# Moving the second half's ranks, sort and first scatters ahead of the last quads and of the first batch's gathers of v

**Profiler page.** How to read it: one execution, slowest core, us unless ns; L and a number is a source line. 1 busy time by engine, 2 the same in 40 slices (tenths; PEclk the granted TensorE clock), 3 DMA queues, 4 the chain that set the end, 5 groups by cost and what they waited for, 6 DMA issues and landing times. The chain is left out here.

```text
span 2706.0 us, 60149 instructions
## 1 busy us (share of the span) xinstructions
PE 2466.1 (91%) x21320; PEld 1953.2 (72%) x21320; DVE 1829.6 (68%) x6175; ACT 1322.3 (49%) x2673; POOL 513.2 (19%) x696
## 2 busy tenths in 40 slices
PE   4999999999999999999998378899788988698998
PEld 3888888888878888888887255555456676587776
DVE  5676767676777677676765567877776537454677
ACT  3444544454445444454453256666565653354543
POOL 2000000000000000000000021101156515776451
PEclk9999999999999999999999689999899999899999
DMA  3000000000000000000000100000015673577421
GB/s 97 2 26 26 26 1 26 26 26 20 7 27 27 25 3 26 26 26 1 26 9 5 36 1 9 9 9 9 1 33 149 180 198 94 149 220 214 117 54 29
DMA packets 168143, 135.36 MB, mean 50 GB/s; under 512 B 18784, under 2 KB 157152, under 8 KB 166368
## 3 DMA queue, kind: packets, MB, share of 16 engines
q1 hardware_dynamic: 151600, 105.40, 13.6%
q0 software_dynamic: 12288, 25.19, 3.1%
q10 hardware_dynamic: 4016, 1.38, 0.2%
HBM read 91.80 MB, written 58.98 MB: 56 GB/s over the span
## 5 line engine op out<-in xcount | busy, mean ns | idle before, releaser
L723 PE MATMUL bank<-V,PT 128*128 128x65 f32 x2048 | 255.9, 278 | 0.0
L350 ACT ACTIVATE AOT<-bank 128x512 f32<-128x512 f32 x128 | 77.2, 603 | 359.7 <-PE bank L740 359.7
L1451 DVE TENSOR_REDUCE b_MX<-bank 128x1 f32<-128x512 f32 (+3 forms) x304 | 193.9, 656 | 79.6 <-PE bank L1592 40.8
L723 PEld LDWEIGHTS bank<-V,PT 128*128 128x128 f32 x2048 | 238.2, 191 | 8.8
L332 ACT ACTIVATE tmp<-bank 128x512 f32<-128x512 f32 x264 | 166.9, 655 | 139.9 <-PE bank L681 139.8
L1195 ACT ACTIVATE b_PTb<-bank,b_scal 128x512 f32<-128x512 f32 x288 | 185.8, 689 | 89.1 <-PE bank L1620 47.7
L1110 POOL DMA_INDIRECT b_G<-sorted_out,b_POS x192 | 182.3, 949 | 209.5 <-DMA sorted_out<-b_OB 132.4
L274 POOL TENSOR_TENSOR hlo<-hT,hhi 128x512 fp32r<-128x512 f32 x17 | 27.2, 1599 | 980.7 <-ACTq L323 980.7
L1100 POOL DMA_INDIRECT sorted_in<-b_Y,b_POS x192 | 184.9, 963 | 57.7 <-issue 57.1
L551 DVE TENSOR_TENSOR PT<-bank,mask 128x512 f32<-128x512 f32 x256 | 164.2, 683 | 12.4 <-PE bank L706 12.4
L1226 ACT ACTIVATE b_Pb<-bank,b_nb 128x512 f32<-128x512 f32 x128 | 86.8, 682 | 174.5 <-DVE b_nb L1513 174.5
(11 more groups left out here) (258 smaller groups left out, 6008.5 us busy)
## 6 DMA issues: line engine op xcount, KB each, us to landing
b_WB<-c_leaves SPq DMA_DIRECT2D x288, 97.0 KB
sorted_in<-c_zero SPq DMA_DIRECT2D x96, 192.0 KB, 3.4
b_XB<-sorted_in SPq DMA_DIRECT2D x72, 256.0 KB, 3.3
sorted_out<-b_OB SPq DMA_DIRECT2D x72, 256.0 KB
xl<-L_attn_x SPq DMA_DIRECT2D x17, 256.0 KB, 2.9
x_mid<-xo SPq DMA_DIRECT2D x17, 256.0 KB, 2.0
b_X<-x_mid SPq DMA_DIRECT2D x8, 512.0 KB, 4.2
out<-b_O SPq DMA_DIRECT2D x16, 256.0 KB, 2.7
```

Of the source, the lines that this page charges most:

```text
L723: ins = pe.matmul(ps[h][:, j * W:(j + 1) * W], PT[:, (2 * p + h) % 4, j, :], V[:, s % 2, 8 * half + 2 * j + h, :], start=False, stop=True, ...
L1451: freed(st, dve.tensor_reduce(mine[:, part, h:h + heads], ps, AX.X, ALU.max))
```

**Old kernel.**

- median of 3 runs: 2714.24 us (2711.71 to 2717.81)
- profiled execution: 2707.75 us, span 2706.0 us
- PE busy: 2466.1 us, 91%
- DVE busy: 1829.6 us, 68%
- ACT busy: 1322.3 us, 49%
- POOL busy: 513.2 us, 19%
- POOL gathers (L1110): 192 transfers, 949 ns each
- POOL scatters (L1100): 192 transfers, 963 ns each
- PE waits for a block of sorted tokens, 2000 us to the end: 32.5 us, 9 times, longest 16.7 us

**Task.**

```python
def _fff(x, node_w, node_b, w1, b1, w2, b2):
    xf = x.reshape(-1, D)
    cur = jnp.zeros((N,), jnp.int32)
    for _ in range(DEPTH):
        score = jnp.einsum('nd,nd->n', xf, node_w[cur]) + node_b[cur]
        cur = 2 * cur + 1 + (score >= 0).astype(jnp.int32)
    sel = jax.nn.one_hot(cur - N_NODES, N_LEAVES, dtype=xf.dtype)
    hidden = jax.nn.relu(jnp.einsum('nd,ldh->lnh', xf, w1) + b1[:, None, :]) * sel.T[:, :, None]
    return jnp.einsum('lnh,lho->no', hidden, w2) + sel @ b2
...
q, k, v = _fff(x, ...), _fff(x, ...), _fff(x, ...)
attn = softmax(einsum('bqd,bkd->bqk', q, k) * scale)
return einsum('bqk,bkd->bqd', attn, v)
```

**Patch.** The last batch's output projection, its normalization, its routing and ranks and the second half's totals (wo, yn, yT, nd, rk, ct) are put some ticks earlier. A new step "sd" at the tick of the third tree's last quad makes DVE finish the second half's sort; before, it was woven into the first four steps of the last attention. On POOL the second half's first 32 scatters come before the first batch's gather of v, and each later set of scatters comes one batch of gathers earlier.

```diff
-        at(base + 23, ("wo", b, 1))
-        at(base + 28, ("yn", b, 1))
-        at(base + 29, ("yT", b, 1))
-        at(base + 30, ("nd", b))
-        at(base + 35, ("rk", b))
+        at(base + (23 if b < NB - 1 else 22), ("wo", b, 1))
+        at(base + (28 if b < NB - 1 else 25), ("yn", b, 1))
+        at(base + (29 if b < NB - 1 else 25), ("yT", b, 1))
+        at(base + (30 if b < NB - 1 else 26), ("nd", b))
+        at(base + (35 if b < NB - 1 else 28), ("rk", b))
         if b % PER == PER - 1:
-            at(base + 37, ("ct", b // PER))
+            at(base + (37 if b < NB - 1 else 29), ("ct", b // PER))
+    at(len(SPAN) + 14, ("sd", HALVES - 1))
...
             scatter(0, 2, range(sent - 2 * TILES, TILES))
-            for k in range(NT):
+            for k in range(2):
                 gather(0, k)
+            scatter(1, 0, range(TILES))
+            gather(0, 2)
             full(pool, ("wo", NB - 1, 1))
             for b in range(1, NB):
                 for k in range(NT):
                     gather(b, k)
-                if b <= NT:
-                    scatter(1, b - 1, range(TILES))
+                if b < NT:
+                    scatter(1, b, range(TILES))
...
+                elif kind == "sd":
+                    finish("st", st[1])
...
                     _, J, a = st
-                    if J == 4 and a == 0:
-                        finish("st", HALVES - 1)
                     ps = full(dve, st)
```

More of the change, by code:

```diff
@@ L894, in phase_b @@
                 order.append(("pv", b, r))
-        elif st[0] not in ("nf", "hf", "qn", "pre", "xs", "yn"):
+        elif st[0] not in ("nf", "hf", "qn", "pre", "xs", "yn", "sd"):
             order.append(st)
```

**Outcome.** Run time went up by 1.2%.

The changed kernel takes 2748.88 us (median of 4 runs, 2745.89 to 2752.5) against 2716.01 us before. The ratio is 1.0124, 95% interval 1.0103 to 1.0144: slower by 33 us.

A forecast was written before the change was run, and what follows sets the result against it. POOL's queue of indirect transfers, one each 1.26 us, was taken to bound this stretch. Batch 3's transposes come 35 us late, less a 7 us wait that goes, leaving 28 us: 2741 us, range 2726 to 2752.

The forecast's parts named there:

- The scatters cannot use POOL's idle time: POOL's 41 us idle before 2251: scatters need the sort, ending near 2252, so the queue starts no earlier.
- 32 scatters and 8 gathers stand before the first product with v, about 2305 us; PE loses 42 us there: First product with v: 50 us of transfers plus 3 us landing put it at about 2305 instead of 2263.
- the term for the sort's end: DVE's sort after the copy for the last quad (2241 before): about 14 us of instructions, ending near 2252.
- The transposes for batch 3 need 168 transfers, 212 us, and land at 2467: Batch 3's transposes, before at 2432: 96 scatters and 72 gathers from 2252, plus landing, make them 35 us late.
- The 7 us wait after it goes: PE's 7.3 us wait for later scattered blocks around 2480 disappears, leaving 28 us of the 35 us delay.

**Why the prediction was right.**

**The main cause.** POOL issues its scatters and gathers in one queue, one each 1.26 us, and from the sort to the gathers of batch 3 that queue is never idle. The change put the gathers of v of batch 0 and all later ones behind 32 scatters more. PE needs the gathers first (before, it stood ready for the first product with v at 2259.6 us, 2263.12 less 3.57) and the scatters' results only 60 us later (it reached the first quad at 2319.9, 2336.62 less 16.69). So waits for gathered rows grew from 4.6 to 59.5 us while waits for scattered blocks fell from 26.9 to 4.0. With POOL's old order put back and all else of the change kept, the kernel took 2712.12 us, 0.9998 of before (0.9984 to 1.0012): the order of that queue is the whole loss.

**"The scatters cannot use POOL's idle time."** This held. The 41 us in which POOL idled before became 49 us of waiting for the sort. Even with the sort moved ahead of the last four quads the first scatter came only 9.6 us sooner, and the kernel was still at 1.0110 of before.

**"32 scatters and 8 gathers stand before the first product with v, about 2305 us; PE loses 42 us there."** The mechanism was right, the size short: the product came at 2313.22 us, 50 us later than before and not 42. That PE's wait, 43.5 us, looks like the forecast 42 is chance: PE itself reached this product only at 2269.75 us, 10 us later than before, after a wait of 4.7 us for softmax tiles that DVE took up at 2260.59, right after its sort. The missing 8 us are the term for the sort's end: 2252 was forecast, 2260.55 came. DVE's copy for the last quad and the first and last instruction of the sort behind it, then two of PE's waits, in the kernel after:

```profile
2245.53 0.69 DVE L1505 COPY b_XT<-bank 128x512 f32<-128x512 f32 x1 [2.99 <-PE bank L1694]
2246.13 0.18 DVE L1382 TENSOR_SCALAR b_srt<-b_srt 128x48 f32<-128x48 f32 x1
...
2260.37 0.18 DVE L1411 TENSOR_TENSOR b_POS<-b_PF,b_RANK 128x24 int32<-128x24 f32 x1
```

```profile
2221.43 1.11 PE L1661 MATMUL bank<-ident,b_Y 128*128 128x128 f32 x4 [4.42 <-ACT b_Y L1174]
...
2263.18 1.97 PE L1732 MATMUL bank<-ident,b_Pb 128*128 128x128 f32 x8 [4.70 <-ACT b_Pb L1229]
```

The sort's own length was right (2246.13 to 2260.55, 14.4 us for 14). Some 3 us were lost in the forecast's own sum: 14 us of sort behind a copy at 2241 end at 2255 and not at 2252. The other 5 us are the copy, at 2245.5 instead of 2240.5. About 2 us of these are the later start of the whole stretch in this trace. The rest goes with PE's wait of 4.4 us for the normalized rows of the last batch, which the quads had covered before and the earlier ticks laid bare; no run tested that this wait is the cause.

**"The transposes for batch 3 need 168 transfers, 212 us, and land at 2467."** The count held: from 2261.36 us to the end of the 168th transfer's slot at 2473.0 (2471.72 plus 1.26) it is 211.6 us, and PE ended its wait at 2476.5. It is 9 us later than forecast, as the queue started 9 us after the forecast 2252.

**"The 7 us wait after it goes."** This failed. At the last tree's first quads the waits for scattered blocks fell only from 7.3 to 4.0 us (3.2 and 0.8), though the scatters had been issued 70 us before. Another queue held these loads: SP starts them, in the order of its own program, behind the stores of the tree before (sorted_out), which wait for ACT, and with four loads of weights (c_leaves) after each. SP's timeline in the kernel after:

```profile
2504.51 10.61 SPq L1083 DMA_DIRECT2D sorted_out<-b_OB  x4
2515.17 0.50 SPq L1043 DMA_DIRECT2D b_XB<-sorted_in  x1
2516.57 2.33 SPq L1052 DMA_DIRECT2D b_WB<-c_leaves  x4
2518.95 0.42 SPq L1043 DMA_DIRECT2D b_XB<-sorted_in  x1
...
2521.93 0.42 SPq L1043 DMA_DIRECT2D b_XB<-sorted_in  x1
```

The second and third load were issued 3.5 and 4.2 us before PE started on them (2522.47 and 2526.11). PE's matmuls behind these waits were also slower: the granted clock from 2518.5 to 2533.7 us is 0.66, against 0.78 in the same stretch before (2474.5 to 2490.0). From the product with v ahead of these quads to the one behind them PE took 17.3 us (2516.42 to 2533.76), before 17.6 (2472.41 to 2490.03): 0.3 us came back, not 7.

**The sum.** 28 us were forecast (35 less 7; on 2714.24 that makes 2742, 1 us more than was written), 33 came (2748.88 against 2716.01). In the traces, counted from the gather of k of batch 0, the product with v behind batch 3's transposes comes 42.1 us later (2480.46 against 2436.43, less the 2.0 by which that gather itself came later; 35 were forecast, the rest is the late queue) and the end 41.5 us later, so that hardly anything of the 7 us came back. By the traces the forecast was thus some 13 us short, by the medians 5. One trace of each kernel carries several us either way and the medians are the measure, but that the number came so close owes something to chance; that the order of POOL's queue is the cause does not.

**Whether one local wait was the price.** It was not. With v of batch 0 gathered first again the kernel took 2743.09 us, 32.9 us more than the kernel before beside it, and the wait of 43 us turned into waits of 27.6 and 8.8 us at batch 1 and 7.6 and 7.1 us at batch 2. With only the first 32 scatters early it took 2732.45 us: the wait ahead of the first product stayed at 45.0 us and those at batch 2 went. The first set thus costs some 22 us (2732.45 against 2710.23 of the kernel before beside it), the later sets the rest.

**What to carry to other kernels.**

When one engine issues all indirect transfers and its timeline has no gap, a transfer can only be moved ahead by moving others back; compare, for each, when its consumer needs it. Here 40 us of scatters for a quad that PE reached at 2320 us went ahead of 10 us of gathers for a product that it reached at 2260. A wait of one engine is worth moving work for only into a gap that can be used: look at what the work itself depends on (here the sort), not only at where the queue is empty. And a wait that vanishes when work is moved within a solid queue is to be looked for at the next consumer of that queue.

**What the runs showed of the hardware.**

PE was slow after each long wait. Of these windows of the kernel after (us; busy us with instructions of PE, PEld, DVE, ACT, POOL; then the granted clock, DMA share and GB/s), the first holds the wait ahead of the first product, the third the waits of batch 2:

```profile
2254.00:2313.00 59.00, 11.03 (x35) 5.94 (x32) 12.67 (x31) 6.88 (x18) 39.27 (x41) 0.60 0.16 49
2313.00:2367.00 54.00, 51.63 (x312) 39.67 (x313) 37.00 (x129) 20.76 (x53) 40.97 (x43) 0.96 0.38 107
...
2389.00:2404.00 15.00, 1.39 (x6) 0.99 (x7) 0.00 (x0) 1.00 (x2) 11.34 (x13) 0.60 0.56 147
```

The granted clock is 0.60 in both idle stretches, near the lower of its levels, 1.2 of 2.4 GHz, and 0.96 between them. The first 16 matmuls after the 43.5 us wait took 3.78 us, those of the later steps 1.95 us, so a long wait costs a little more than its length; the prediction had not counted this. Otherwise the queue behaved evenly: nearly all scatters and gathers took 0.94 to 1.00 us of POOL and 1.25 to 1.26 us from start to start, in the stretch in which PE waited as in those in which it worked. The exceptions are few: in the kernel before three gathers between 2260 and 2272 us took 1.09 to 1.38 us, and no run shows why.
